# A graph network on one core: VectorE's order of work in a step of the gather-and-sum pass

### What does this kernel compute?

```python
h = relu(bn(concatenate([f, dsum[rows_dom]], -1) @ W_unite + b_unite))
s = segment_sum(h, rows_dom, n)
msg = segment_sum(s[src_e], dst_e, n)
h2 = concatenate([h, msg[rows_dom]], -1) @ W_gconv + b_gconv
h2 = relu(bn(h2))
agg = segment_sum(h2, rows_src, n)          # sums over the source nodes
```

### What does the change do?

In the step function of VectorE the block that builds the row one-hots `e_oDT` of round n and the scatter's one-hots `e_o` moves from the head to the end, behind the additions of round n - 1 and the subtraction of round n - 2. The scatter's one-hots are now those of tile group `4 * i + b - (LAG - 2)`, one group further ahead than before. The buffers and the other engines' code stay as they are.

```diff
@@ -1404,15 +1404,6 @@
             turn_steps(dve, round_b, MR + 3)
 
             def round_d(i, b, rows):
-                n, n4, n_i = stage_of(i, b, 0, MR)
-                if rows and n is not None:
-                    dve.wait_ge(S(f"e_row{b}"), (n_i + 1) * 16 + ROW_B)
-                    wait_count(dve, S("d_z"), n - 1)
-                    V.tensor_scalar(e_oDT[:, b % 2, :], e_drow[:, b, :], pcol[:], None, ALU.is_equal).then_inc(S("d_tr"), 1)
-                m, m4, _ = stage_of(i, b, LAG - 1, MT)
-                if m is not None:
-                    wait_count(dve, S("d_sc"), m - 3)
-                    onehots(e_o[:, m4, :], iotab[:], slm, m * H, H).then_inc(S("d_o"), 1)
                 u, u4, _ = stage_of(i, b, 1, MR)
                 if rows and u is not None:
                     dve.wait_ge(S("d_c"), u + 1)
@@ -1429,6 +1420,15 @@
                     wait_count(dve, S("d_lo"), v - 1)
                     V.scalar_tensor_tensor(out=four(e_r[:, v4 % 2, :]), in0=four(e_s[:, v4 % 2, :]), scalar=0.0, in1=part("d", v4, 0),
                                            op0=ALU.max, op1=ALU.subtract).then_inc(S("d_r"), 1)
+                n, n4, n_i = stage_of(i, b, 0, MR)
+                if rows and n is not None:
+                    dve.wait_ge(S(f"e_row{b}"), (n_i + 1) * 16 + ROW_B)
+                    wait_count(dve, S("d_z"), n - 1)
+                    V.tensor_scalar(e_oDT[:, b % 2, :], e_drow[:, b, :], pcol[:], None, ALU.is_equal).then_inc(S("d_tr"), 1)
+                m, m4, _ = stage_of(i, b, LAG - 2, MT)
+                if m is not None:
+                    wait_count(dve, S("d_sc"), m - 3)
+                    onehots(e_o[:, m4, :], iotab[:], slm, m * H, H).then_inc(S("d_o"), 1)
 
             after(dve, "accb")
             mark(V.tensor_tensor(NT_[2], psN, NT_[2], ALU.add), "s")
```

### What does the profiler show before the change?

One profiled execution on the slowest core, in us unless ns is written; L12 is line 12 of the kernel. 1 busy time (PEld: TensorE's weight loads), 2 busy tenths in 40 slices (PEclk: granted clock), 3 DMA queues, 4 the chain that ended last, 5 costly groups with the idle time before them and its releaser, 6 DMA issues.

```text
span 5562.6 us, 124920 instructions
## 1 busy us (share of the span) xinstructions
PE 3622.8 (65%) x25820; PEld 2390.6 (43%) x25881; DVE 3731.2 (67%) x15368; ACT 965.5 (17%) x2597; POOL 2824.5 (51%) x3351
## 2 busy tenths in 40 slices
PE   3655555564665666544857776666788877768777
PEld 2444444433444444432245555542555554422232
DVE  8866666668999999968665555543677774442223
ACT  2000000011221212100022222210555550000000
POOL 0677777766777777726787777710333330000000
PEclk9999999999999999976867777767999995579999
DMA  1111111135555555537769888984677775549776
GB/s 43 30 30 31 34 30 30 30 112 102 125 125 125 126 125 125 116 55 227 225 186 266 259 260 255 251 209 194 188 218 217 218 208 121 156 190 390 305 296 272
DMA packets 903712, 904.88 MB, mean 163 GB/s; under 512 B 336882, under 2 KB 805874, under 8 KB 903089
## 3 DMA queue, kind: packets, MB, share of 16 engines
q1 hardware_dynamic: 608892, 693.76, 40.0%
q0 software_dynamic: 92464, 100.07, 9.3%
q10 hardware_dynamic: 202224, 109.47, 6.9%
HBM read 644.83 MB, written 257.98 MB: 162 GB/s over the span
## 4 chain that ended last, share of the span: by engine, by line
DVE 22%; DMA 21%; PE 18%; POOL 15%; issue 15%; ACTq 3%; ACT 3%; DVEq 2%; SPq 0%; another core or an unknown queue 0%; POOLq 0%
POOL slots L564 13%; DMA h_d<-WK 12%; PE ps L1919 5%; DMA WK<-A_sd 5%; DVE WK L1112 5%; PE ps L2075 4%; DVE WK L1089 3%; DVE WK L1107 3%; DMA WK<-A_ds 2%; PE ps L1868 2%; POOL F L610 2%; ACTq L518 2%; DVE WK L1420 1%; DVE WK L1424 1%; ACT WK L1680 1%
## 5 line engine op out<-in xcount | busy, mean ns | idle before, releaser
L610 POOL DMA_INDIRECT F<-p_d,srci x832 | 828.5, 996 | 221.8 <-issue 190.7
L564 POOL DMA_INDIRECT slots<-small x782 | 810.5, 1036 | 231.6 <-issue 231.6
L601 POOL DMA_INDIRECT F<-y_d,NR x832 | 806.4, 969 | 222.0 <-issue 191.3
L1919 PE MATMUL ps<-WK,xb 128*64 128x512 bf16 (+3 forms) x2049 | 510.5, 374 | 97.8 <-DMA WK<-A_sd 41.6
L1838 PE MATMUL ps<-WK 128*128 128x64 f32 x1664 | 408.4, 427 | 136.1 <-ACT WK L1576 135.3
L1762 PE MATMUL ps<-WK 25*128 25x25 f32 x1564 | 342.3, 384 | 237.3 <-DVE WK L923 237.3
L2075 PE MATMUL ps<-F,WK 128*128 128x64 bf16 x4224 | 403.6, 217 | 89.1 <-DVE WK L1089 37.6
L1762 PEld LDWEIGHTS ps<-WK 25*128 25x128 f32 x1564 | 336.9, 327 | 261.9 <-DVE WK L923 134.3
L1838 PEld LDWEIGHTS ps<-WK 128*128 128x128 f32 x1664 | 370.4, 328 | 158.5 <-issue 158.5
L1089 DVE TENSOR_SCALAR WK<-iotab,slm 128x128 bf16<-128x128 bf16 x1408 | 341.4, 306 | 135.2 <-PE ps L2075 135.2
L1107 DVE SCALAR_TENSOR_TENSOR WK<-WK,ps 128x128 f32<-128x128 f32 x1248 | 422.8, 339 | 1.8 <-DMA A_sd<-WK 1.3
(11 more groups left out here) (395 smaller groups left out, 7578.4 us busy)
## 6 DMA issues: line engine op xcount, KB each, us to landing
WK<-A_sd SPq DMA_DIRECT2D x125, 832.0 KB, 7.8
WK<-A_sd SPq DMA_DIRECT2D x125, 768.0 KB, 7.7
WK<-dlrow_d SPq DMA_DIRECT2D x624, 128.0 KB
A_sd<-WK SPq DMA_DIRECT2D x939, 64.0 KB
WK<-A_ds SPq DMA_DIRECT2D x50, 832.0 KB, 7.9
h_d<-WK ACTq DMA_DIRECT2D x208, 192.0 KB
WK<-h_d SPq DMA_DIRECT2D x208, 192.0 KB, 3.8
g_d<-WK POOLq DMA_DIRECT2D x208, 192.0 KB
```

What stands on the lines that cost most here:

```text
L564: nc.gpsimd.indirect_dma_start(out=slots, out_offset=bass.IndirectOffsetOnAxis(ap=idx[0:lanes, b, k:k + 1], axis=0), in_=rec[0:lanes, b, k ...
L601: nc.gpsimd.indirect_dma_start(out=l_y[:, n % 4, k, :], out_offset=None, in_=table, in_offset=bass.IndirectOffsetOnAxis(ap=yidx[:, n * H + ...
L610: nc.gpsimd.indirect_dma_start(out=pgr[:, n % 3, k, :], out_offset=None, in_=p_d, in_offset=bass.IndirectOffsetOnAxis(ap=srci[:, n * H + k ...
L1919: last = nc.tensor.matmul(ps[0:rows, c, 0:c_w], lhs, rows_in[:, j % 5, c_at - at:c_at - at + c_w], start=begin, stop=end)
```

### What were the times without the change?

| | |
|---|---|
| time, median of 3 runs | 5577.66 us (5555.65 to 5580.25) |
| the profiled execution: its time, its span | 5564.25 us, 5562.6 us |
| busy share over the span: PE, DVE, ACT, POOL | 65%, 67%, 17%, 51% |
| window 3900 to 4100 us, in the d pass's rounds: PE, DVE, ACT busy | 149.28, 140.16, 110.65 us of 200 |
| window 4600 to 4700 us, steps without rounds: PE, DVE, ACT busy | 81.27, 46.11, 0.00 us of 100 |

### Did it help?

The kernel now needs 1.4% more time.

The changed kernel takes 5647.75 us median (5642.64 to 5652.12, 4 runs) where the kernel before takes 5577.26 us (5555.65 to 5580.25, 4 runs): ratio 1.0135, 95% interval [1.0108, 1.0161]. It is 70 us slower; the prediction was 5665 us.

The account below looks back on a forecast made before the run. The prediction took the d pass's loop of TensorE's z products, ScalarE's copy and two VectorE additions as the bound: 208 steps times 0.42 us are 87 us more, giving 5665 us, range 5615 to 5715.

Parts of the forecast that it names:

- Point 1: VectorE's d pass: one-hots are not in the additions' way; in 198 steps the addition waited for ScalarE's copy, 152.0 us in all.
- Point 2: Scatter's one-hots in the d pass: one step more of lead for them buys nothing.
- Point 3: Row one-hots in the d pass, now behind additions and subtraction: 0.60 us more on the loop, 3.41 us at least.
- Point 4: d pass: where TensorE or ScalarE was later, part of the 0.60 us disappears; step 0.42 us longer, about 3.75 us.
- the rival forecast: ScalarE's issuing sets nearly every d-pass step: not slower, about 5580 us; chance of within 0.5% 0.15.
- The step that the prediction started from: One d-pass step before the change: really 3.33 us, 660 us for 198 steps.

### Why was the prediction right?

**The main cause: the row one-hots moved onto the loop that sets the step.** TensorE's z products of a round need two things of VectorE, the additions of the round before and the row one-hots of their own round. Before the change the row one-hots of a round came ahead of those additions, in time in which VectorE would have waited for ScalarE, so that they were ready when the additions ended. After it they come behind the additions and one subtraction, and in the step read off in each timeline the z products begin 1.11 us after the start of the second addition instead of 0.57 (on average over the rounds 1.12 instead of 0.71). Nothing else in VectorE's order changed: the end of one step and the head of the next are the same place in its stream, so that the same kinds of instructions still follow one another, and in the place where VectorE made the row one-hots of round n + 1 it now makes those of round n. The pass grew from 680.0 to 757.8 us between its first and last z product, and the kernel from 5577.26 to 5647.75 us. With the row one-hots alone put back at the head of the step the kernel took 5582.08 us, a ratio of 1.0017; with the row one-hots between the additions and the subtraction it took 5609.3 us, 1.0068, about half of the loss. Written back at the head by themselves, the scatter's one-hots run in the same order as in the changed kernel, and the time stayed: 5640.99 us, 1.0128.

**Point 1, that the one-hots were not in the additions' way: right.** The prediction read it from the first addition's waits, which ended with ScalarE's copy in 198 of some 200 steps (152.0 us). After the change the addition still waits for ScalarE, 208.0 us in 177 steps. The change did not even clear the way: moved to the end of a step, the one-hots still run between the subtraction and the next step's additions. The wait grew from 0.77 to 1.18 us each time because the step grew longer.

**Point 2, that one step more of lead for the scatter's one-hots buys nothing: right, for a simpler reason.** There is no more lead. The block moves back by one step's additions and the group number moves forward by one, so that the scatter's one-hots of a group stand between the same additions as before; the prediction took the new number for more lead. With the row one-hots put back at the head, the scatter's one-hots came ahead of the row one-hots, earlier by one instruction, and the kernel was 0.17% slower than before, not faster.

**Point 3, 0.60 us more between the additions and the z products: 0.54 measured.** The sum took the time from the end of the second addition to the end of the row one-hots from the timeline of before. That the same place could be read there is no accident, since VectorE's order of kinds is the same. After the change these two ends lie 0.59 us apart (4004.59 and 4005.18); the z products follow 0.10 us behind the row one-hots, where they followed 0.15 us behind the addition.

**Point 4, that part of it disappears where TensorE or ScalarE was the later one: right, though its size was put and not worked out.** The forecast was 0.42 us a step of 0.60; measured were 0.376 of 0.54 (3.661 - 3.285), in both cases 70%. That the shares agree so closely is luck in part. 0.376 times 208 steps are 78 us, against the forecast 87. The means over the rounds of the two timelines show both engines. From the start of the second addition to the z products it was 0.71 us and is 1.12: 0.41 more and not 0.54, since in 47 rounds of before the z products began 1.0 us or more behind that start, when TensorE was still at other products. From the end of the z products to ScalarE's copy it was 0.26 us and is 0.14, so that 0.12 us of ScalarE's lateness disappear. Against this the z products themselves last 1.47 us instead of 1.41, and 0.02 us more lie ahead of the first addition. Before, ScalarE issued tile loads between two copies, and its queue was a large part of the chain of waits through the pass. Here are the shares by line from 3950 to 4550 us, before and then after:

```profile
by line: ACTq L518 13.6%; issue 11.7%; DVE WK L1420 10.0%; DVE WK L1424 9.9%; ACT WK L1680 9.1%; PE ps L2089 7.8%; PE ps L2087 7.6%; PE ps L2075 7.1%; ACTq L468 6.5%; ACT WK L1638 5.6%; PE ps L2088 5.5%; PE ps L2064 1.8%; PE ps L2066 0.9%;
```

```profile
by line: issue 13.7%; PE ps L2089 12.2%; PE ps L2087 11.9%; DVE WK L1411 9.6%; ACT WK L1680 8.8%; PE ps L2088 8.5%; DVE WK L1427 7.1%; ACTq L518 4.6%; PE ps L2075 3.8%; DVE WK L1415 3.3%; ACTq L468 3.0%; DVE WK L1421 2.7%; DVEq L1089 2.5%;
```

Before, the loads' issuing (L518) and the register loads ahead of it (L468) held 13.6% and 6.5%, the three lines of z products 20.9%. After, the issuing is down to 4.6% and 3.0%, the z products are at 32.6%, and the row one-hots (L1427), not among the lines shown of before, stand at 7.1%. The chain has moved from ScalarE's queue to the way through TensorE and VectorE. That is also why the rival forecast, 5580 us with ScalarE's issuing in charge of nearly every step, did not come.

**The size: 5665 us forecast, 5647.75 measured.** Of the difference of 17 us about 9 lie in the step, which grew by 78 and not by 87 us in all. The other 8 lie between the profiled executions, whose spans are 83 us apart, and the medians, which are 70 apart: the profiled execution of the kernel before, at 5564.25 us, was 13 us under its median. The step that the prediction started from, 3.33 us, was 0.05 too long: its 660 us contain some 6 us ahead of the first z product. This did not enter the time, which was added up from the 0.42.

**SyncE's loads are not the cause.** SyncE loads the row numbers of a later round once the row one-hots of an earlier one are done, so that it, too, waits for the row one-hots more often: from 3900 to 4560 us 176 times and 294.0 us, where it was 16 times and 107.1 us. But VectorE was idle for 0.0 us ahead of its 177 row one-hots in that window, so it never waited for these loads, and TensorE's idle time ahead of turning the rows (L2064) went down, from 25.0 to 19.0 us. With the row one-hots between the additions and the subtraction SyncE waited nearly as much, 177 times and 271.4 us, at half the loss.

**TensorE's clock is not the main cause.** Granted clock and busy time per engine, 4100 to 4500 us (the clock is the seventh figure, 1 is full speed), before, after and with the row one-hots back at the head:

```profile
4100.00:4500.00 400.00, 324.28 (x3626) 234.76 (x3624) 306.11 (x968) 221.25 (x484) 152.50 (x242) 0.95 0.77 217
```

```profile
4100.00:4500.00 400.00, 283.32 (x3279) 217.34 (x3276) 274.62 (x875) 199.94 (x438) 139.89 (x218) 0.91 0.74 197
```

```profile
4100.00:4500.00 400.00, 301.59 (x3516) 237.24 (x3513) 283.46 (x938) 215.02 (x470) 147.07 (x234) 0.87 0.75 211
```

The clock was 0.91 in the changed kernel, where the same window before the change had 0.95; but it was lowest, 0.87, in the kernel that had nearly all of the time back, and 0.95 in the one with the row one-hots between the additions and the subtraction, which had half of the loss. What it can have added is the 0.06 us by which the z products of a round lasted longer, about 11 of the 78 us. And the time of an execution did not follow its clock: the changed kernel took 5642.64 us at a mean granted clock of 0.776 and 5647.14 us at 0.879.

### What carries over to other kernels?

In a loop over several engines, an instruction placed behind the one that hands work on lengthens the loop if the same receiver also needs its result; placed ahead, in time in which the engine waits for its own input, it costs nothing. Before moving work "out of the way" of an instruction, look at what ended that instruction's wait: if it was another engine every time, nothing was in its way. And when a block moves as a whole, write out the order over two steps and follow each of its instructions to its reader. The end of one step and the head of the next are the same place, so what counts is which round an instruction there belongs to: here the scatter's one-hots stayed what they were, and the row one-hots, one round later than before, cost 70 us.

### What was not expected?

The same VectorE instructions took very different times, and the long ones are mostly those that GpSimd's work overlaps. The four one-hots of the scatter are 0.73 us together at 4305.52 in the run with the row one-hots between additions and subtraction, where GpSimd's subtraction (L618) starts at 4306.13; they are 1.16 us at 4005.10 in the changed kernel, where that subtraction (4005.52 to 4006.21) falls into them. Here are the means over 3900 to 4560 us (busy us, mean ns), first for the kernel before, then for the one with the row one-hots back at the head:

```profile
L1089 DVE TENSOR_SCALAR WK<-iotab,slm 128x128 bf16<-128x128 bf16 x740 | 213.7, 352 | 0.0
```

```profile
L1089 DVE TENSOR_SCALAR WK<-iotab,slm 128x128 bf16<-128x128 bf16 x704 | 129.4, 248 | 0.0
L1411 DVE TENSOR_SCALAR WK<-WK,pcol 128x512 bf16<-128x512 bf16 x192 | 120.4, 627 | 0.7 <-issue 0.3
```

With the row one-hots at the head the scatter's one-hots ran ahead of GpSimd's subtraction (248 ns each instead of 352), and it was the row one-hots (L1411) that met it: 627 ns instead of the 348 of before. There the start decided who lost. In the 144 steps in which GpSimd's subtraction had begun first, the row one-hots took 0.78 us (median) and the subtraction 0.67. In 47 steps the row one-hots had begun 0.02 to 0.04 us ahead of it; they took their 0.34 to 0.35 us, and the subtraction took 0.84. The Trainium skill says in "GPSIMD Engine Reference", section "Specifications", that GpSimd shares its SBUF interfaces with VectorE and that there is contention with VectorE's instructions that run in a 2-port performance mode or have two SBUF inputs; the trace agrees in that these one-hots, or else the subtraction, run slower when the two overlap, but no run here shows by which port.

None of it made a kernel faster. With the row one-hots between additions and subtraction the scatter's one-hots were short too, 247 ns each, and that kernel was 0.68% slower than before; VectorE's busy time in this pass does not set the step, the order in which it hands on its results does.
